# Input tiles requested four batches ahead, and the attention accumulator copied before an exponential

## The edit

The x of `prepare` has four buffers in place of two, each with its own semaphore; four loads are issued at the start, and a load waits for the normalisation of four batches earlier in place of two. In `attend`, in the step in which a unit's accumulator is complete, the copy comes before the step's first exponential in place of after it. In `attend_latent` it comes before the last of step 1's four exponentials in place of after that one. (`pv` counts the products with v that are done, `o_copied` the copies.)

```diff
--- before.py
+++ after.py
@@ -335,11 +335,12 @@
 
     l = L.index
     heads = P // L.head_rows
+    AHEAD = 4
     xn, v = w["xn0"], w["v0"]
     with ExitStack() as ctx:
         sb, psum, sem = alloc(nc, ctx)
         S = lambda name: L.semaphore(f"a_{name}")
-        x = sb(f"a{l}_x", [P, 2, TPB, P])
+        x = sb(f"a{l}_x", [P, AHEAD, TPB, P])
         stats = sb(f"a{l}_stats", [P, 2, TPB, 6])
         mean_var = sb(f"a{l}_mv", [P, 2, TPB, 2])
         sd = sb(f"a{l}_sd", [P, 2, TPB])
@@ -351,7 +352,7 @@
         ps_v = psum(f"a{l}_ps_v")[:, :].rearrange("p (t n) -> p t n", n=P)
         ps_j = [[psum(f"a{l}_ps_j{j}{s}") for s in range(2)] for j in range(2)]
 
-        x_in = [S(f"x_in{s}") for s in range(2)]
+        x_in = [S(f"x_in{s}") for s in range(AHEAD)]
         part_out = [[S(f"{n}_out{s}") for s in range(2)] for n in "qk"]
         var_done, sd_done, normed, stat = S("var"), S("sd"), S("normed"), S("stat")
         turned, xT_done, rstd_done = S("turned"), S("xT"), S("rstd")
@@ -367,8 +368,8 @@
             def _(sp):
                 def load(b):
 
-                    wait(sp, normed, TPB * (b - 1))
-                    sp.dma_start(x[:, b % 2], x_view[b]).then_inc(x_in[b % 2], 16)
+                    wait(sp, normed, TPB * (b - AHEAD + 1))
+                    sp.dma_start(x[:, b % AHEAD], x_view[b]).then_inc(x_in[b % AHEAD], 16)
 
                 def store_parts(b, j):
 
@@ -379,11 +380,11 @@
                         sp.dma_start(dst[:, part], parts[:, j, b % 2, part].bitcast(F32)
                                      ).then_inc(part_out[j][b % 2], 16)
 
-                load(0)
-                load(1)
+                for b in range(AHEAD):
+                    load(b)
                 for b in range(BATCH):
-                    if b + 2 < BATCH:
-                        load(b + 2)
+                    if b + AHEAD < BATCH:
+                        load(b + AHEAD)
                     for j in range(2):
                         store_parts(b, j)
                 for j in range(2):
@@ -395,10 +396,10 @@
                 def measure(b):
 
                     s = b % 2
-                    dve.wait_ge(x_in[s], 16 * (b // 2 + 1))
+                    dve.wait_ge(x_in[b % AHEAD], 16 * (b // AHEAD + 1))
                     wait(dve, sd_done, b - 1)
                     for t in range(TPB):
-                        dve.bn_stats(stats[:, s, t, :], x[:, s, t, :]).then_inc(stat, 1)
+                        dve.bn_stats(stats[:, s, t, :], x[:, b % AHEAD, t, :]).then_inc(stat, 1)
                     dve.wait_ge(stat, TPB * (b + 1))
                     for t in range(TPB):
                         dve.bn_aggr(mean_var[:, s, t, :], stats[:, s, t, :]).then_inc(var_done, 1)
@@ -410,7 +411,7 @@
                     dve.reciprocal(rstd[:, s, :], sd[:, s, :]).then_inc(rstd_done, 1)
                     dve.wait_ge(rstd_done, b + 1)
                     for t in range(TPB):
-                        dve.tensor_scalar(xn[:, b, t, :], x[:, s, t, :], mean_var[:, s, t, 0:1],
+                        dve.tensor_scalar(xn[:, b, t, :], x[:, b % AHEAD, t, :], mean_var[:, s, t, 0:1],
                                           rstd[:, s, t:t + 1], ALU.subtract, ALU.mult).then_inc(normed, 1)
 
                 def split(b, j):
@@ -1299,6 +1300,12 @@
 
                 def step(b, offset):
                     _, _, kb, n, u = at(b, offset)
+                    if kb == LAG and inside(u - 1, UNITS):
+
+                        act.wait_ge(pv, TPB * u)
+                        if inside(u - 2, UNITS):
+                            act.wait_ge(filled, item(b, offset + 1 - TPB, TURN)[0] + 1)
+                        act.activation(o[:, :], ps_o[:, :], ACT.Copy).then_inc(o_copied, 1)
                     for pair in range(2):
                         if inside(n, STEPS):
                             act.wait_ge(s_mm, 2 * n + pair + 1)
@@ -1309,12 +1316,6 @@
                                 probs[:, offset % PROBS, 2 * pair:2 * pair + 2, 0:wide],
                                 pair_scores(kb, pair),
                                 ACT.Exp, scale=L.scale).then_inc(exps, 1)
-                        if pair == 0 and kb == LAG and inside(u - 1, UNITS):
-
-                            act.wait_ge(pv, TPB * u)
-                            if inside(u - 2, UNITS):
-                                act.wait_ge(filled, item(b, offset + 1 - TPB, TURN)[0] + 1)
-                            act.activation(o[:, :], ps_o[:, :], ACT.Copy).then_inc(o_copied, 1)
 
                 all_steps(act, step)
 
@@ -1997,19 +1998,27 @@
                                 act.wait_ge(done, 16 * len(X_SLOTS) * xb)
                         for i in range(2):
                             act.activation(x_parts[:, X_HI[i], :], x_made[:, i, :], ACT.Copy).then_inc(x_hi, 1)
-                    for i in range(scores - scores // 2, scores):
+                    def leave_o():
+
+                        if kb == LAG - 1 and inside(u - 1, UNITS):
+
+                            act.wait_ge(pv, TPB * u)
+                            if inside(u - 2, UNITS):
+                                act.wait_ge(filled, item(b, offset + 1 - TPB, "out")[0] + 1)
+                            act.activation(o[:, :], ps_o[:, :], ACT.Copy).then_inc(o_copied, 1)
+
+                    late = range(scores - scores // 2, scores)
+                    for i in late:
+                        if i == late[-1]:
+                            leave_o()
                         weigh(b, offset, i)
+                    if not late:
+                        leave_o()
                     if kb == 0 and inside(fu, UNITS):
                         act.wait_ge(summed, fu + 1)
                         if inside(eu, UNITS):
                             act.wait_ge(qk_in[eg], 16 * LOADS * (eb + 1))
                         act.activation(parts[:, side, K_HI], k_sum[:, :], ACT.Copy).then_inc(k_hi, 1)
-                    if kb == LAG - 1 and inside(u - 1, UNITS):
-
-                        act.wait_ge(pv, TPB * u)
-                        if inside(u - 2, UNITS):
-                            act.wait_ge(filled, item(b, offset + 1 - TPB, "out")[0] + 1)
-                        act.activation(o[:, :], ps_o[:, :], ACT.Copy).then_inc(o_copied, 1)
                     xb, xg, xu = unit_at(b, offset, 6)
                     if kb == 2 and inside(xu, UNITS):
                         if inside(xu - GROUPS, UNITS):
```

## What the kernel has to compute

```python
xn = _layernorm(x)
q = (xn @ Wq + bq).reshape(B, N, 16, 8); k = ...; v = ...     # first attention
q, k = q @ Wp, k @ Wp                                          # per head
s = softmax(q @ k.T / sqrt(8)) @ v                             # not causal, 512 x 512 per head
g = silu(moe(xn)); x = x + s * g

xn = _layernorm(x)
q, k, v = split(xn @ c_attn_w.T + c_attn_b)                    # second attention
q_lat, k_lat, v_lat = ...                                      # per head to 32, with rotary positions
att = softmax(where(causal, (q_lat @ wqk_w.T + wqk_b) @ k_lat.T * 32 ** -0.5, -inf))
s = (att @ v_lat @ l2o_w.T + l2o_b) @ cproj_w.T + cproj_b
g = silu(moe(xn)); x = x + s * g
```

## Baseline

| | |
|---|---|
| time, median of 3 | 2936.02 us (2935.59 to 2945.23) |
| the profiled execution: time, span | 2941.66 us, 2939.8 us |
| PE busy | 2625.7 us (89%) |
| DVE busy | 1896.2 us (65%) |
| ACT busy | 1432.6 us (49%) |
| POOL busy | 1237.3 us (42%) |

### Profiler output for the unedited kernel

How to read it: one execution, slowest core, us unless ns; L and a number is a source line. 1 busy time by engine, 2 the same in 40 slices (tenths; PEclk the granted TensorE clock), 3 DMA queues, 4 the chain that set the end, 5 groups by cost and what they waited for, 6 DMA issues and landing times. The chain is left out here.

```text
span 2939.8 us, 62390 instructions
## 1 busy us (share of the span) xinstructions
PE 2625.7 (89%) x15822; PEld 1834.9 (62%) x15822; DVE 1896.2 (65%) x4690; ACT 1432.6 (49%) x2301; POOL 1237.3 (42%) x1821
## 2 busy tenths in 40 slices
PE   6759999999999968999957289999999998899998
PEld 4425455545454537999956156666666665799998
DVE  4578888888888822322237578888888885333344
ACT  1236666666666632222235046666666665344433
POOL 0022212121212124554011268888888886355523
PEclk8759999999999988999965589999999999999999
DMA  4583333333333345665269188888888884777765
GB/s 141 145 254 70 61 70 61 69 63 68 60 71 60 71 179 195 209 214 177 70 175 300 34 186 199 193 197 191 197 190 197 190 198 119 206 229 230 219 182 156
DMA packets 462915, 448.25 MB, mean 152 GB/s; under 512 B 84080, under 2 KB 323184, under 8 KB 461552
## 3 DMA queue, kind: packets, MB, share of 16 engines
q1 hardware_dynamic: 408624, 356.57, 49.1%
q0 software_dynamic: 21296, 55.68, 5.4%
q10 hardware_dynamic: 32912, 35.01, 4.7%
HBM read 212.64 MB, written 106.50 MB: 109 GB/s over the span
## 5 line engine op out<-in xcount | busy, mean ns | idle before, releaser
L1336 DVE TENSOR_REDUCE d_maxima<-d_ps_m 128x1 f32<-128x512 f32 x1024 | 676.4, 688 | 110.7 <-PE d_ps_m L1409 101.0
L1308 ACT ACTIVATE normed<-d_ps_s 128x1024 f32<-128x1024 f32 x512 | 503.8, 1022 | 352.8 <-PE d_ps_s L1390 352.8
L1963 ACT ACTIVATE d_probs<-d_ps_s 128x512 f32<-128x512 f32 (+1 forms) x704 | 365.7, 562 | 238.4 <-PE d_ps_s L2162 236.4
L1409 PE MATMUL d_ps_m<-d_k,d_q 96*128 96x512 f32 x1024 | 398.0, 433 | 16.7 <-DVE d_ps_o L1324 16.3
L826 PEld LDWEIGHTS c_ps_y<-c_down,c_hT 128*128 128x128 f32 x3328 | 403.0, 192 | 9.2
L826 PE MATMUL c_ps_y<-c_down,c_hT 128*128 128x128 f32 x3328 | 406.2, 275 | 0.0
L814 PE MATMUL c_ps_h<-c_xT,c_up 128*128 128x256 f32 x1664 | 401.5, 385 | 0.0
L862 POOL DMA_INDIRECT routed<-c_y,c_tags x288 | 277.6, 964 | 290.2 <-DVE c_y L999 216.0
L2053 DVE CUSTOM_DVE_ANT_0 d_masked<-d_ps_m,mask 128x384 f32<-128x384 f32 (+1 forms) x512 | 298.6, 621 | 114.4 <-PE d_ps_m L2187 113.1
L1409 PEld LDWEIGHTS d_ps_m<-d_k,d_q 96*128 96x128 f32 x1024 | 196.3, 192 | 272.8 <-DVE d_maxima L1336 220.9
L1390 PE MATMUL d_ps_s<-d_q,d_k 98*128 98x512 f32 x1024 | 333.3, 408 | 0.0
(11 more groups left out here) (282 smaller groups left out, 3624.7 us busy)
## 6 DMA issues: line engine op xcount, KB each, us to landing
d_qk<-d_parts SPq DMA_DIRECT2D x768, 128.0 KB
c_down<-in_down SPq DMA_DIRECT2D x152, 256.0 KB
d_x<-d_x_parts ACTq DMA_DIRECT2D x192, 128.0 KB, 2.9
c_up<-in_up SPq DMA_DIRECT2D x76, 258.0 KB
c_up<-in_up SPq DMA_DIRECT2D x76, 256.0 KB
c_rows<-slots_in SPq DMA_DIRECT2D x144, 132.0 KB, 2.6
d_q<-q SPq DMA_DIRECT2D x128, 128.0 KB
slots_in<-pads POOLq DMA_DIRECT2D x18, 528.0 KB, 4.3
```

Source lines behind the costliest of these rows:

```text
L1308: act.activation(probs[:, offset % PROBS, 2 * pair:2 * pair + 2, 0:wide], pair_scores(kb, pair), ACT.Exp, scale=L.scale).then_inc(exps, 1)
L1336: dve.tensor_reduce(maxima[:, h, qb:qb + 1], ps_m[r][:, :], AX.X, ALU.max).then_inc(drained, 1)
L1409: mm = pe.matmul(bank[:, 0:wide], q[g][0:M_ROW, h, qb * P:(qb + 1) * P], k[g][0:M_ROW, h, 0:wide], start=True, stop=True)
L1963: act.activation(probs[kb][:, i * heads:(i + 1) * heads, :], ps_s[r][:, 0:heads * wide].rearrange("p (h n) -> p h n", h=heads), ACT.Exp, s ...
```

## Measured

Faster: a run takes 2.5% less time than it did.

The changed kernel takes 2863.92 us (median of 4 runs, 2859.03 to 2870.73) against 2935.81 us: 72 us less, a ratio of 0.975 with a 95% interval of 0.9722 to 0.9779. The prediction was 2881 us. Its own allowances, prepare giving 35 us in place of 15 and the attentions giving back half of their 40 us, run from about 2861 to 2901 us.

The account below looks back on a forecast made before the run. PE was taken as nearest its limit or fed by a serial hand-over in all three stages. First attention 29, second 11 and prepare 15 us made 55 off 2936, so 2881 us; the range was about 2861 to 2901 us.

Parts of the forecast that it names:

- prepare giving 35 us in place of 15: Prepare: the favourable end of the range, where removing the wait for x gives 35 us, not the counted 15.
- the attentions giving back half of their 40 us: Both attentions: the unfavourable end of the range, with DVE as the new limit taking back half of 29 + 11 us.
- 29 of the 35.5 us: First attention: the copy placed first fits ACT's idle time, PE's wait vanishes, and 29 of its 35.5 us are gained.
- VectorE as a possible new limit: Attentions: DVE might become the limit once PE is freed, so that they give back half their gain.
- the step that failed: Prepare: of DVE's 3.84 us wait for x per batch only some 0.65 us is gained, 8 us for 13 batches.
- a surcharge for the clock: Prepare: shorter PE gaps may raise its low granted clock, so 15 us is counted instead of 8.
- the term of 11 us: Second attention: moving the copy ahead of one exponential gains 11 of PE's 16.7 us wait; DVE is close behind.
- the selection behind the delayed exponential has slack: Second attention: the exponential comes later by part of a copy, and GpSimd's selection behind it can absorb that.
- The way to end slower: Both attentions: delayed exponentials make PE wait for score banks, 74 us lost against 55 won, about 2955 us; slower had 0.03.

## Review

### Why the prediction was right in its direction and range, and wrong in its terms

The kernel went from 2935.81 to 2863.92 us, 72 us less, for two causes of about the same weight. In the first attention TensorE no longer waits 0.56 us per unit for the copy of its accumulator (35.5 us over 63 units): with the copy moved there alone the kernel took 39 us less (ratio 0.9878). In prepare VectorE no longer waits for x (49 us in the trace): with the buffers and early loads alone the kernel took 31 us less (0.9903). The moved copy in the second attention, alone, changed nothing that could be measured (0.9994, interval 0.998 to 1.0008). By medians the three sum to 31 + 39 + 4 = 74 us, so they do not help or hinder one another visibly.

**First attention: the mechanism was right, the size too small.** The prediction read that the accumulator was complete at 602.73 us while ScalarE idled until 603.66, so that the copy of 0.59 us fits in front of the exponential. The copy starts there after the change, and the wait is gone. The term was sized at 29 of the 35.5 us; the only reason named is VectorE as a possible new limit, which would give some back. It did not: TensorE's waits in the stage are down to 1.3 us in total, and VectorE's maxima still waited 65 us for TensorE. The stage became 38.9 us shorter, 35.5 of it the waits and 2.9 of it shorter busy time of the same matmuls (795.7 to 792.7 us). Moving the copy the other way, behind both exponentials, made the kernel 67 us slower, and a unit 1.00 us longer where the forward move made it 0.59 us shorter, so it is this wait that carries the stage.

**Prepare: the step that failed is that little of the wait for x is on the path.** The prediction compared VectorE's sum with v (at 93.85) with the end of the product it needs (93.05) and priced the 3.84 us of waiting for x at 0.65 us per batch (the two times are 0.80 us apart), 8 us in all and 15 with a surcharge for the clock. It took TensorE's times as given. But TensorE was itself waiting for the loop, 41.4 us for normalised tiles, 6.3 of it at the start:

```profile
PE a_ps_x L480 <- DVE normed L413: 41.4, 15, 6.3
```

What paced a batch before the change is seen in the timeline around the statistics that start at 90.96 us:

```profile
86.83 0.59 SPq L371 DMA_DIRECT2D a_x<-in_x  x1
...
87.17 1.12 PE L480 MATMUL a_ps_x<-kept_in,normed 128*128 128x128 f32 x4 [4.57 <-DVE normed L413]
...
88.08 1.72 PE L497 MATMUL a_ps_r<-first,a_xT 128*128 128x8 f32 x8
...
89.65 2.05 PE L486 MATMUL a_ps_j<-a_xT,wk 128*128 128x512 f32 x2
...
92.16 0.72 DVE L419 SCALAR_TENSOR_TENSOR a_parts<-a_ps_j,bq,a_parts 128x512 fp32r<-128x512 f32 x1
...
92.95 1.19 SPq L379 DMA_DIRECT2D q<-a_parts  x2
...
94.24 1.19 SPq L379 DMA_DIRECT2D k<-a_parts  x2
...
94.66 1.11 DVE L413 TENSOR_SCALAR normed<-a_x,a_mv,a_rstd 128x128 f32<-128x128 f32 x4
95.48 0.59 SPq L371 DMA_DIRECT2D a_x<-in_x  x1
```

The load issued at 86.83 lands 4.1 us later and starts the statistics. Two microseconds after these VectorE has split q; SyncE issues the stores of q and then of k, 2.5 us for both, and only then, at 95.48, the next load. The parts sum to the period: 4.1 + 2.0 + 2.5 = 8.65 us from load to load. VectorE's 3.8 us of waiting and 4.8 us of work, up to the end of its normalisation, come to nearly the same sum, but it is not that normalisation that released the load: the load starts 0.29 us before the normalisation beside it ends (94.66 + 1.11 = 95.77), and the one that frees its buffer had ended a batch earlier, near 87.1. The load stood behind the stores in SyncE's program order. The change gives more buffers and also puts each load two batches earlier in that order. Two buffers with the load ahead of the stores were not tried, so it stays open whether the added buffers were needed.

With the wait gone, batches last 5.8 to 7.0 us and the granted clock of the stage is 0.92 in place of 0.77 of full speed; both are means over stretches at 1.2 and at 2.4 GHz. In the batches shown, the transpose, router, k and v matmuls take 0.66, 0.96, 1.10 and 1.05 us in place of 1.12, 1.72, 2.05 and 1.56. So the term was 31 us and not 15.

That the load and not the clock was what held the batches before is shown: with two extra matmuls per batch the granted clock of the stage rose to 0.88, batches at the low and at the high clock both lasted 8.6 us, and the time did not change (ratio 1.0003). With three buffers in place of four the gain was the same (0.9892), at a granted clock of 0.87. Once the load is out of the way the clock does count: in the changed kernel, from 37 to 111 us, the two batches whose k took 2.05 and 2.06 us (statistics at 55.13 and 85.86 us) last 7.0 us from statistics to statistics, those with k at 1.10 us 5.8. An estimate from these: at a lasting low clock some 13 x (8.65 - 7.0) = 21 us of the gain would be left. That case was not run.

The Trainium skill ("TensorE: Matmul & The Clock Gate", part 1) says that TensorE's clock is gated by how busy the engine has recently been, and is 1.2 GHz when idle. The stage agrees in kind: TensorE's waits for the normalised tile fell from 41.4 to 25.5 us, and the granted clock rose from 0.77 to 0.92.

The Trainium skill ("SBUF — State Buffer", the DMA setup-cost knee) gives a transfer a fixed cost of about 2 us besides its bytes. An estimate by that page's fit is 2.6 us for 256 KB. The trace before has 2.6 us at the shortest and a median of 4.1 us from issue to landing, most of the loads being issued right behind the stores of q and k. The measurement decides.

**Second attention: the term of 11 us was wrong.** The prediction said that the selection behind the delayed exponential has slack. The wait of 16.7 us for the copy did go, but with this move alone waits of 9.6 us for that selection on GpSimd (1.5 before), 2.9 us for exponentials (0.5 before) and 1.4 us for a transfer stood in the trace instead, and the kernel took 4 us less by medians, within the noise. GpSimd is busy 630 of 758 us in this stage (83%), which the prediction had not priced; that this is why the slack was missing fits the waits, but no run varied it.

**The way to end slower did not come.** The prediction named as the strongest way to a slower kernel that the delayed exponentials would lead TensorE to wait for score banks, 0.59 us in each of 126 units. In the whole changed kernel this wait is 3.1 us. In the first attention ScalarE had 1.10 us of idle time in front of the exponential, enough for the copy.

**The sum.** The prediction's 29 + 11 + 15 = 55 us were 39 + 4 + 31 = 74 in the runs of one part each. The result of 2864 us is inside what the prediction allowed for, about 2861 to 2901 us, by 3 us. That was in part luck: the allowance of 35 us for prepare covered a mechanism that the prediction did not have, and the second attention's term, 7 us too large, offset most of the first's, 10 us too small.

### What to carry to other kernels

Where an engine's wait sits inside a loop, follow the chain back from what it waits for until it closes on itself, the queue that issues the transfers included: here load, statistics, split of q, two stores and the next load summed to the whole 8.65 us of a batch. A wait inside such a chain is at stake until the next chain closes, even where a later hand-over shows little slack, because the engine at that hand-over was fed by the same loop. A load that stands behind stores in one engine's program waits for them, though its buffer is free.

A copy that frees an accumulator belongs into the idle time in front of the other work of its engine, if the accumulator is complete by then; compare the two times in one timeline. Where the engine that a move delays feeds one that is nearly full, as GpSimd was in the second attention (83% busy), reckon with a moved wait and not a removed one.

### What the runs showed of the hardware that was not expected

A low granted clock stood beside gaps much shorter than a batch. Before the change, from 36 to 156 us, TensorE sat idle in front of each batch's transposes for 1.1 to 4.6 us of some 8.7 us; the stage was granted 0.77, and k's matmuls took 2.05 us in some batches and 1.10 in others. In the first attention, with the copy behind both exponentials, a gap of 1.44 us in every 14.3 us unit went with a granted clock of 0.98 and 17 us more busy time for the same matmuls; gaps of 0.52 us in 13.3 us went with 1.00. Raising the clock gave nothing while another chain set the period: 0.77 to 0.88 with extra matmuls, at a ratio of 1.0003 (0.999 to 1.0015).
